# A transformer block with a routed feed-forward: row tiles turned by DMA transposes instead of TensorE, with deeper look-ahead

## The chip, the cores and the metric

The kernel runs on one core of a Trainium2 chip. The metric is the device time of one execution in microseconds. Its engines are TensorE (PE), VectorE (DVE), ScalarE (ACT), GpSimd (POOL) and SyncE (SP, which here only issues DMAs).

## What is computed

`x` is [32, 128, 512]. Each of the 32 batches first gets an attention of its 8 heads over a context, then 4096 token rows of 512 pass a feed-forward with one shared expert and 8 routed ones, two for each token:

```python
x = x + xcond(_layernorm(x), ctx, ctx, itok)          # 8 heads, 512 x 512 scores, one log-length scale
h = _layernorm(x).reshape(-1, 512)
shared = silu(h @ shared_gate_w) * (h @ shared_up_w) @ shared_down_w      # 512 -> 256 -> 512
top_val, top_idx = jax.lax.top_k(h @ router_w, 2)                         # 8 experts
probs = zeros.at[arange(T)[:, None], top_idx].set(sigmoid(top_val))
xin = probs.T[:, :, None] * h[None]
gate, up = split(einsum('etd,edf->etf', xin, gate_up_w))                   # 512 -> 2 * 256
out = x + shared + einsum('eti,eid->etd', silu(gate) * up, down_w).sum(0)
```

## The kernel before

Everything is laid out by hand: each engine has one instruction stream in order, and semaphores tie them together. `attention` runs batches b = -1 to 31 in 16 steps each; beside its own work its engines load the gate, up and down weights, take their norms (`square_weight`, `sum_weight`, `weight_norm`), and POOL scales and splits them into an f16 high and low half (`convert`, chunks of 512 columns). Its result x2 goes to `x2_dram` tile by tile, the last ones after the attention (`finish`).

`feed_forward` (from L905 on) then works on tiles of 128 rows. Matrix products of f32 precision are three f16 products of high and low halves (`WHOLE`: high x high, high x low, low x high), so gate_up is 12 matmuls of 512 columns (L1759 in the shared stage, L1838 in the experts) and down is 6 (L1779, L1857). All of these contract over the model dimension, so a tile must first be turned: rows on partitions become columns.

Stage one, route and shared expert, is a loop of 32 + LEAD = 41 steps. Step s turns tile s: ACT norms its rows into `xn` (L1576), PE turns them with four f32 transposes into PSUM (`turn`, L1730), ACT copies the result to `xt_32` for the router (L1590) and its f16 high half to `xt` (L1600), DVE subtracts for the low half (`low`, L1353). PE multiplies with the f32 router (L1747), DVE takes the two best of 8 (`top`). Tile j = s - LEAD gets gate_up, silu, hidden, two transposes of the hidden tile (`turn_hidden`, L1769), down, and DVE adds into x2 (`accumulate`, L1382), which SP writes to `out`. Every four tiles POOL scatters the tokens' entries (token, value, scale, shift: 16 bytes) to their expert's list in `list_dram` (`list_tokens`, L1246, eight DMAs a group), once also 16 pad scatters (`list_pads`, L1236). It computes the rows' scales two tiles at a time (`scale_rows`, L1174 to L1180), AHEAD = 4 steps ahead, and scales and splits the experts' down weights (`scale_of`, `low_part` L1227) with ACT. At the end the list is read back (`load_list`, `list_ids`, `turn_list`, `read_list`).

Stage two, the experts, takes TILES = 71 tiles. POOL gathers 128 rows of x2 by index (`gather`, L1289), ACT norms them with listed scale and shift (`norm_rows`, L1648), PE turns them (L1730), ACT and DVE make the halves, PE does gate_up_expert, turn_hidden and down_expert, ACT scales the result (`copy_y`, L1666) and POOL adds it to `out` by an accumulating indirect DMA (`add_y`, L1308). An add waits for the one before last, and at the first and last tile of an expert for the last too. The order on PE in a pass is gate_up(i), turn(i + 1), down(i - 1), turn_hidden(i). Gathers run five tiles ahead, x2 loads six.

## Time and profile before

| | |
|---|---|
| three runs | 1312.29, 1309.60, 1312.11 us; median 1312.11 |
| profiled execution | 1310.46 us, span of its instructions 1308.7 us, mean granted clock 0.966 |
| PE / DVE / ACT / POOL busy | 1185.7 (91%) / 895.7 (68%) / 917.0 (70%) / 848.4 (65%) us |
| DMA | 181.72 MB in 129356 packets, mean 139 GB/s |

Busy time is an average over three parts with different limits: the attention (to about 743 us), the route with the shared expert (to about 971 us) and the experts. The page's 40 slices are 32.7 us each. Where a stage's own pace is wanted, the timeline of one tile tells it, and the waits of an engine tell who holds it.

### The profile page before, as it was taken

What the parts mean: (1) busy time and instruction counts of PE and PEld (TensorE: products, weight loads), DVE (VectorE), ACT (ScalarE), POOL (GpSimd) and SP (SyncE); (2) the same over time, 40 slices, a digit from 0 to 9 for tenths busy, and PEclk for the clock granted to TensorE, in tenths of its full rate; (3) what the DMA queues carried; (4) which work ended last, traced back from release to release, by engine and by line L of the source; (5) the groups of instructions that cost most, each with busy time, mean ns of one, the idle gap of its engine ahead of it and who ended that gap; (6) DMA issues with size and microseconds to landing.
All of it is one profiled execution on the core that took longest, in us unless ns stands there. A gap on an engine that the chain in (4) does not pass through costs nothing.

```text
span 1308.7 us, 26993 instructions
## 1 busy us (share of the span) xinstructions
PE 1185.7 (91%) x9144; PEld 497.0 (38%) x9153; DVE 895.7 (68%) x1411; ACT 917.0 (70%) x1361; POOL 848.4 (65%) x1110
## 2 busy tenths in 40 slices
PE   2888999999999989999999877989999999999996
PEld 0222222223222322332323354555555555555553
DVE  6987899899989979999999464656643333333332
ACT  1686798899989878889888843657345555556553
POOL 6455566885699898999982266468525555555553
PEclk9998899999999989999999857999999999999998
DMA  4377755465555555655554661332135666666665
GB/s 128 101 242 228 218 161 160 141 179 152 168 143 178 151 163 142 184 155 168 171 143 124 185 222 33 94 86 66 50 107 98 121 117 111 120 112 119 124 115 73
DMA packets 129356, 181.72 MB, mean 139 GB/s; under 512 B 29950, under 2 KB 63742, under 8 KB 129224
## 3 DMA queue, kind: packets, MB, share of 16 engines
q1 hardware_dynamic: 110632, 142.26, 36.9%
q0 software_dynamic: 18592, 37.73, 16.4%
q8 instruction: 79, 1.29, 0.4%
q14 instruction: 53, 0.43, 0.1%
HBM read 109.15 MB, written 70.24 MB: 137 GB/s over the span
## 4 chain that ended last, share of the span: by engine, by line
PE 44%; DMA 19%; issue 11%; POOL 10%; ACT 7%; DVE 4%; SPq 3%; POOLq 1%; ACTq 0%; DVEq 0%
PE o_ps L758 16%; DMA out_dram<-f_x,ids_all 15%; PE score_ps L739 8%; PE score_ps L720 8%; PE f_gu_ps L1759 4%; ACT probs L636 4%; PE f_down_ps L1779 3%; PE f_plan_ps L1747 2%; DVE neg_max L567 2%; ACT o_sb L643 2%; POOL f_x_first L1289 2%; SPq L262 1%; DMA stack<-nm_rows 1%; POOL list_dram L1236 1%; PE turn_ps L697 1%
## 5 line engine op out<-in xcount | busy, mean ns | idle before, releaser
L567 DVE TENSOR_REDUCE neg_max<-score_ps 128x2 f32<-128x1024 f32 x512 | 606.8, 1213 | 68.0 <-PE score_ps L720 63.6
L636 ACT ACTIVATE probs<-score_ps 128x1024 f32<-128x1024 f32 x512 | 522.1, 1023 | 97.4 <-PE score_ps L739 90.6
L758 PE MATMUL o_ps<-probs,v_t 128*32 128x256 f32 x4096 | 334.0, 398 | 18.3 <-ACT o_sb L643 16.6
L720 PE MATMUL score_ps<-stack 48*128 48x512 f16 x1024 | 205.9, 399 | 42.9 <-DMA stack<-split_dram 27.4
L739 PE MATMUL score_ps<-stack 50*128 50x512 f16 x1024 | 203.2, 393 | 7.8 <-DMA stack<-nm_rows 6.1
L1308 POOL DMA_INDIRECT out_dram<-f_x,ids_all x71 | 112.4, 1583 | 133.9 <-ACT f_x L1666 64.1
L1838 PE MATMUL f_gu_ps<-gate_up,f_xt 128*128 x852 | 195.5, 379 | 0.0
L758 PEld LDWEIGHTS o_ps<-probs,v_t 128*32 128x32 f32 x4096 | 83.0, 108 | 160.4 <-issue 152.4
L739 PEld LDWEIGHTS score_ps<-stack 50*128 50x128 f16 x1024 | 49.2, 93 | 207.3 <-issue 114.1
L1377 DVE TENSOR_TENSOR f_hid_t<-f_ht_ps,f_hid_t 128x256 f16<-128x256 f32 x103 | 43.7, 424 | 118.1 <-ACT f_hid_t L1617 118.1
L1516 DVE SCALAR_TENSOR_TENSOR f_hid<-f_gu_ps,up_scale_all,f_gate 128x256 f32<-128x256 f32 x71 | 34.3, 483 | 129.9 <-ACT f_gate L1657 129.9
L1838 PEld LDWEIGHTS f_gu_ps<-gate_up,f_xt 128*128 128x128 f16 x852 | 83.3, 98 | 84.5
L1857 PE MATMUL f_down_ps<-f_down,f_hid_t 128*128 x426 | 103.5, 379 | 0.6 <-ACT f_hid_t L1617 0.6
L720 PEld LDWEIGHTS score_ps<-stack 48*128 48x128 f16 x1024 | 51.2, 94 | 138.0 <-ACT probs L636 73.6
L1657 ACT ACTIVATE f_gate<-f_gu_ps,gate_scale_all 128x256 f32<-128x256 f32 x71 | 33.7, 475 | 88.2 <-PE f_gu_ps L1838 88.2
L1759 PE MATMUL f_gu_ps<-gate_up,f_xt 128*128 128x512 f16 x384 | 91.9, 391 | 0.0
L1289 POOL DMA_INDIRECT f_x_first<-x_dram,ids_all x71 | 69.7, 982 | 31.3 <-issue 16.4
L1648 ACT ACTIVATE f_xn<-f_x_first,x_shift_all,x_scale_all 128x512 f32<-128x512 f32 x71 | 57.5, 810 | 40.0 <-DMA f_x_first<-x_dram,ids_all 39.8
L427 POOL TENSOR_SCALAR nm_scaled<-neg_max 128x16 f32<-128x16 f32 x64 | 16.7, 260 | 98.1 <-DVE neg_max L567 98.1
L1246 POOL DMA_INDIRECT list_dram<-p_entry,p_slot x64 | 63.0, 985 | 25.2 <-issue 17.8
L1617 ACT ACTIVATE f_hid_t<-f_ht_ps 128x256 f16<-128x256 f32 x103 | 38.7, 376 | 45.6 <-PE f_ht_ps L1769 45.3
L413 POOL TENSOR_SCALAR q_norm<-x_in,moments,q_scale 128x512 f32<-128x512 f32 x31 | 64.4, 2079 | 0.0
(248 smaller groups left out, 1613.1 us busy)
## 6 DMA issues: line engine op xcount, KB each, us to landing
stack<-split_dram SPq DMA_DIRECT2D x384, 64.0 KB, 2.3
split_dram<-split_sb SPq DMA_DIRECT2D x64, 256.0 KB, 3.6
o_dram<-o_sb SPq DMA_DIRECT2D x128, 128.0 KB, 4.0
x_in<-in_x_dram SPq DMA_DIRECT2D x32, 256.0 KB, 3.6
ctx_sb<-in_ctx_dram SPq DMA_DIRECT2D x32, 256.0 KB, 3.9
gate_up<-in_L_ffn_gate_up_w_dram SPq DMA_DIRECT2D x8, 1024.0 KB, 6.7
num<-o_dram SPq DMA_DIRECT2D x32, 256.0 KB
x_again<-in_x_dram SPq DMA_DIRECT2D x32, 256.0 KB
```

The costliest lines, as they stand in the source:

```text
L413: nc.gpsimd.tensor_scalar(q_norm[:, :], x_in[:, p], moments[:, 0:1], q_scale[:, 1:2], ALU.subtract, ALU.mult).then_inc(q_normed, 1)
L567: nc.vector.tensor_reduce(neg_max[:, t % 2, pair // 2, :, column_of:column_of + 1], score_ps[:, (2 * n) % SCORE_RING], AX.X, ALU.max, nega ...
L636: nc.scalar.activation(probs[:, n % PROBS_RING], score_ps[:, slot], ACT.Exp, scale=1.0 / SCORE_SCALE)\
L720: last = nc.tensor.matmul(score_ps[:, (2 * n) % SCORE_RING, half], stack[rows, t % 2, 0, pair, g * P:(g + 1) * P], stack[rows, t % 2, 1, p ...
L739: last = nc.tensor.matmul(score_ps[:, (2 * (n + STEPS) + 1) % SCORE_RING, half], stack[rows, t % 2, 1, pair, g * P:(g + 1) * P], stack[row ...
L758: last = nc.tensor.matmul(o_ps[row:row + SLOT, cols], v_t[:, t % 2, g, 2 * pair + half, :], probs[:, n % PROBS_RING, half, q * L // 2:(q + ...
L1246: G.indirect_dma_start(out=entries, out_offset=bass.IndirectOffsetOnAxis(ap=slot[:, g, k, r:r + 1], axis=0), in_=entry[:, GROUP * g + r, k ...
L1289: G.indirect_dma_start(out=rows_at(i), out_offset=None, in_=x_rows, in_offset=bass.IndirectOffsetOnAxis(ap=keep["ids"][:, i:i + 1], axis=0))\
L1308: G.indirect_dma_start(out=out_rows, out_offset=bass.IndirectOffsetOnAxis(ap=keep["ids"][:, i:i + 1], axis=0), in_=y_at(i), in_offset=None ...
L1759: last = nc.tensor.matmul(gu_ps[:, j % 2], xt[:, j % XT_RING, x_part, c], chunk_16(w16, E * DC + c, w_part), start=(x_part + w_part + c == ...
L1838: last = nc.tensor.matmul(gu_ps[:, j % 2], xt[:, j % XT_RING, x_part, c], w16[:, bass.ds(start, 2 * F)], start=(x_part + w_part + c == 0), ...
L1857: last = nc.tensor.matmul(down_ps[:, j % 2], hid_t[:, j % 2, h_part, c], down_16[:, bass.ds(start, D)], start=(h_part + w_part + c == 0), ...
```

## The change

Rows are no longer turned by PE. For each tile, ACT norms the rows (`norm_rows`) and writes the f16 high half beside the low half that DVE subtracts, both in row order, to `rows` (128 x 1024 f16); SP turns this in one DMA transpose from SBUF to SBUF into `xt` and also writes it to a new `rows_dram`. The experts gather from `rows_dram` (2 KB a row, as before) and SP turns the gathered tile by a DMA transpose; their norm, copies and subtraction are gone, and the list entries lose scale and shift (ENTRY 4 to 2). The router's weights are scaled and split like the others (one more group and chunk), and its product becomes three f16 products on `xt`. The first three tiles' rows are made by DVE in the attention's last batch. The steps stay 41, but the shared tiles are spread over them (`TILE_AT`: 23 in the first 32 steps, 9 in the last 9). Buffers: x2 ring 17 to 20, xt ring 10 to 12; x2 loads eight steps ahead, gathers eight tiles ahead, scales five. The weight loads of down are spread over every second step, `finish` over steps 1, 4, 6, 8. PE's order in the experts is gate_up(i), turn_hidden(i - 1), down(i - 2).

The core of the diff; renamings and buffers moved between `first_buffers` and `later_buffers` are left out:

```diff
-GROUP_CHUNKS = (DC, FC) + (DC,) * E
+GROUP_CHUNKS = (DC, FC) + (DC,) * E + (1,)
...
+            if b == B:
+                ffn["first_turns"](sp)
...
+            if b == B - 1:
+                ffn["first_scales"](pool)
...
+                    ffn["first_rows"](dve)
...
-LEAD = 9
-X_RING = 17
+HOLD = 9
+FFN_STEPS = B + HOLD
+SHARED_BY = tuple((s + 1) * (B - HOLD) // B if s < B else s + 1 - HOLD for s in range(FFN_STEPS))
+TILE_AT = tuple(n - 1 if n > (SHARED_BY[s - 1] if s else 0) else None for s, n in enumerate(SHARED_BY))
+X_RING = 20
 X_FIRST = 6
+X_AHEAD = 8
+X_SEMS = 10
+G_AHEAD = 8
 G_RING = X_FIRST
 Y_RING = 3
-AHEAD = 4
+AHEAD = 5
+ROW_AHEAD = 2
+ROW_RING = 3
 VALUES = 5
-XT_RING = 10
+XT_RING = 12
+XT_FIRST = 3
+XT_SEMS = G_RING
...
-D_FROM = 12
+D_FROM = 16
 D_STEP = D_FROM + D_CHUNKS // 2
-LIST_STEP = B + LEAD - 3
-ENTRY = 4
+LIST_STEP = B + HOLD - 3
+FINISH_AT = (1, 4, 6, 8)
+ENTRY = 2
...
+    def turned(eng, j):
+        eng.wait_ge(xt_loaded[j % XT_SEMS], 16 * (j // XT_SEMS + 1))
+
+    def turn_rows(sp, t):
+
+        if t < XT_FIRST:
+            sp.wait_ge(first_steps, 3 * (t + 1))
+        else:
+            sp.wait_ge(row_low, t - XT_FIRST + 1)
+        if t == XT_FIRST:
+            sp.wait_ge(before["w_low_done"], W_CHUNKS)
+            sp.wait_ge(before["o_written"], 64 * B)
+        if t >= XT_RING:
+            sp.wait_ge(gu_done, t - XT_RING + 1)
+        sp.dma_start_transpose(out=xt_at(t), in_=rows[:, t % ROW_RING]).then_inc(xt_loaded[t % XT_SEMS], 16)
+        sp.dma_start(rows_dram[t], rows[:, t % ROW_RING]).then_inc(rows_written[t % ROW_RING], 16)
+
+    def first_turns(sp):
+        for t in range(XT_FIRST):
+            turn_rows(sp, t)
...
+        def turn_gathered(i):
+            j = B + i
+            sp.wait_ge(gathered[i % G_RING], 16 * (i // G_RING + 1))
+            sp.wait_ge(gu_done, j - XT_RING + 1)
+            sp.dma_start_transpose(out=xt_at(j), in_=gathered_at(i)).then_inc(xt_loaded[j % XT_SEMS], 16)
+
         sp.wait_ge(before["pv_done"], STEPS * B)
-        for s in range(B + LEAD + 2):
-            if live(s + X_FIRST):
-                load_x2(sp, s + X_FIRST)
-            if s % 2 == 1 and s < 8:
-                finish(s // 2)
-            if live(s - 2, E):
-                sp.dma_start(down_in[:, s - 2], down_w[s - 2].rearrange("(c p) n -> p c n", p=P))\
+        for t in range(X_FIRST, X_AHEAD):
+            load_x2(sp, t)
+        for s in range(FFN_STEPS):
+            j = TILE_AT[s]
+            if live(s + X_AHEAD):
+                load_x2(sp, s + X_AHEAD)
+            if live(s + ROW_AHEAD) and s + ROW_AHEAD >= XT_FIRST:
+                turn_rows(sp, s + ROW_AHEAD)
+            if s in FINISH_AT:
+                finish(FINISH_AT.index(s))
+            if s % 2 == 0 and live(s // 2, E):
+                sp.dma_start(down_in[:, s // 2], down_w[s // 2].rearrange("(c p) n -> p c n", p=P))\
                     .then_inc(down_loaded, 16)
-            if live(s - LEAD - 1):
-                write_out(s - LEAD - 1)
+            if j is not None and live(j - 3):
+                write_out(j - 3)
+        write_out(B - 3)
+        for i in range(TILES):
+            turn_gathered(i)
+            if i in (1, 2):
+                write_out(B - 3 + i)
...
-        for m in range(X_FIRST // 2):
-            scale_rows(m)
         shared_scales()
-        residual(B - 2)
         low_parts = iter(range(D_CHUNKS))
-        for s in range(B + LEAD):
-            if s % 2 == 1 and live(s + AHEAD) and s + AHEAD > X_FIRST:
-                scale_rows((s + AHEAD) // 2)
-            if s == X_FIRST - AHEAD + 1:
+        for s in range(FFN_STEPS):
+            if (s + AHEAD) % 2 == 1 and live(s + AHEAD) and s + AHEAD > X_FIRST:
+                scale_rows(pool, (s + AHEAD) // 2)
+            if s == FINISH_AT[0] + 1:
+                residual(B - 2)
+            if s == FINISH_AT[1] + 1:
                 residual(B - 1)
...
-                pool.wait_ge(normed, B + i - G_RING + 1)
+                turned(pool, B + i - G_RING)
             G.indirect_dma_start(
-                out=rows_at(i), out_offset=None, in_=x_rows,
+                out=gathered_at(i), out_offset=None, in_=all_rows,
                 in_offset=bass.IndirectOffsetOnAxis(ap=keep["ids"][:, i:i + 1], axis=0))\
-                .then_inc(rows_loaded[i % G_RING], 16)
...
-        for i in range(G_RING - 1):
+        for i in range(G_AHEAD):
             gather(i)
         for i in range(TILES):
+            if i + G_AHEAD < TILES:
+                gather(i + G_AHEAD)
             add_y(i)
-            if i + G_RING - 1 < TILES:
-                gather(i + G_RING - 1)
...
+    def first_rows(dve):
+
+        for t in range(XT_FIRST):
+            high, low = rows[:, t, 0:D], rows[:, t, D:]
+            dve.wait_ge(rstd_ready, t // 2 + 1)
+            if t >= XN_RING:
+                dve.wait_ge(first_steps, 3 * (t - XN_RING + 1))
+            nc.vector.tensor_scalar(xn[:, t % XN_RING], x2_at(t), norms[:, t, 0, 0:1], norms[:, t, 0, 1:2],
+                                    ALU.mult, ALU.add).then_inc(first_steps, 1)
+            dve.wait_ge(first_steps, 3 * t + 1)
+            nc.vector.tensor_copy(high, xn[:, t % XN_RING]).then_inc(first_steps, 1)
+            dve.wait_ge(first_steps, 3 * t + 2)
+            nc.vector.tensor_tensor(low, xn[:, t % XN_RING], high, ALU.subtract).then_inc(first_steps, 1)
...
+        def norm_rows(t):
+            act.wait_ge(rstd_ready, t // 2 + 1)
+            n = t - XT_FIRST
+            if n < XN_RING:
+                act.wait_ge(first_steps, 3 * XT_FIRST)
+            else:
+                act.wait_ge(row_low, n - XN_RING + 1)
+            nc.scalar.activation(xn[:, t % XN_RING], x2_at(t), ACT.Identity,
+                                 bias=norms[:, t, 0, 1:2], scale=norms[:, t, 0, 0:1]).then_inc(row_normed, 1)
+
+        def high_rows(t):
+            act.wait_ge(row_normed, t - XT_FIRST + 1)
+            turned(act, t - ROW_RING)
+            act.wait_ge(rows_written[t % ROW_RING], 16 * (t // ROW_RING))
+            nc.scalar.activation(rows[:, t % ROW_RING, 0:D], xn[:, t % XN_RING], ACT.Copy).then_inc(row_high, 1)
...
+        def router(t):
+            turned(pe, t)
             if t == 0:
+                pe.wait_ge(before["w_low_done"], W_CHUNKS)
                 pe.wait_ge(before["nm_copied"], 2 * B)
                 pe.wait_ge(before["v_copied"], B)
                 pe.wait_ge(before["w_normed"], len(GROUP_CHUNKS))
             if t == 1:
+                pe.wait_ge(before["o_copied"], 2 * B)
+            if t >= 2:
+                pe.wait_ge(top_steps, 2 * (t - 1))
+            if t % GROUP == 2 and t > GROUP:
+                pe.wait_ge(slots_done, t // GROUP)
+            if t == GROUP + 2:
+                pe.wait_ge(pads_done, 1)
+            if t == D_STEP + 2:
+                pe.wait_ge(d_normed, 2)
+            for x_part, w_part in WHOLE:
+                for c in range(DC):
+                    last = nc.tensor.matmul(logits_of(t), xt_at(t)[:, x_part * DC + c],
+                                            keep["router_16"][:, w_part, c * E:(c + 1) * E],
+                                            start=(x_part + w_part + c == 0), stop=(x_part == 1 and c == DC - 1))
+            last.then_inc(logits_done, 1)
...
+        of_last = []
+        for i in range(TILES + 2):
+            j = B + i
             if i < TILES:
                 gate_up_expert(i, this)
-            of_next = None
+                of_last.append(this)
             if i + 1 < TILES:
-                of_next = owner(i + 1)
-                turn(B + i + 1)
-            if i == 0:
-                down(B - 1)
+                this = owner(i + 1)
+            if i <= TILES:
+                turn_hidden(j - 1)
+            if i < 2:
+                down(j - 2)
             else:
-                down_expert(i - 1, of_last)
-            if i < TILES:
-                turn_hidden(B + i)
-            of_last, this = this, of_next
+                down_expert(i - 2, of_last.pop(0))
```

## Rows read from the trace of the kernel before

**Rows 1.** The page's slices: busy tenths of PE, POOL, granted clock, DMA share.
```profile
PE   2888999999999989999999877989999999999996
...
POOL 6455566885699898999982266468525555555553
PEclk9998899999999989999999857999999999999998
DMA  4377755465555555655554661332135666666665
```

**Rows 2.** Busy us by stage: window, PE PEld DVE ACT POOL, clock, DMA share, GB/s.
```profile
743.00:758.00 15.00, 11.56 (x56) 9.64 (x52) 6.97 (x32) 8.51 (x16) 4.18 (x8) 0.58 0.71 213
758.00:775.00 17.00, 11.34 (x53) 9.89 (x53) 11.38 (x55) 7.07 (x12) 9.14 (x13) 0.50 1.03 361
...
970.00:1294.00 324.00, 323.06 (x1706) 175.64 (x1705) 114.87 (x215) 189.19 (x353) 174.21 (x135) 1.00 0.63 113
```

**Rows 3.** Timeline, an expert tile on PE: start us, us, line, operation.
```profile
1057.46 0.60 PE L1730 MATMUL f_plan_ps<-ident,f_xn 128*128 128x128 f32 x4
...
1057.89 1.46 PE L1857 MATMUL f_down_ps<-f_down,f_hid_t 128*128 x6
...
1062.00 0.60 PE L1730 MATMUL f_turn_ps<-ident,f_xn 128*128 128x128 f32 x4
```

**Rows 4.** Timeline, a step with router and shared tile on PE.
```profile
823.89 0.95 PE L1747 MATMUL f_plan_ps<-router,f_xt 128*128 128x8 f32 x8
824.70 1.46 PE L1779 MATMUL f_down_ps<-shared_down,f_hid_t 128*128 128x512 f16 x6
...
829.24 0.95 PE L1747 MATMUL f_plan_ps<-router,f_xt 128*128 128x8 f32 x8
```

**Rows 5.** Timeline, shared steps without rows, and the first expert matmul.
```profile
953.67 2.75 PE L1759 MATMUL f_gu_ps<-gate_up,f_xt 128*128 128x512 f16 x12
...
957.78 2.75 PE L1759 MATMUL f_gu_ps<-gate_up,f_xt 128*128 128x512 f16 x12
...
971.64 2.75 PE L1838 MATMUL f_gu_ps<-gate_up,f_xt 128*128 x12
```

**Rows 6.** Timeline of POOL: first and last list scatter, the list's load.
```profile
768.15 1.26 POOL L1246 DMA_INDIRECT list_dram<-p_entry,p_slot  x1 [0.64 <-issue]
...
946.30 0.96 POOL L1246 DMA_INDIRECT list_dram<-p_entry,p_slot  x1 [0.30 <-issue]
950.42 0.95 POOL L1256 DMA_INDIRECT f_listed<-list_dram,p_row_u  x1 [3.15 <-DMA list_dram<-p_entry,p_slot]
```

**Rows 7.** POOL's waits from 768 to 947.3 us: total, times, longest.
```profile
POOL f_base L1174 <- DVE f_moments L1331: 27.7, 7, 5.7
...
POOL list_dram L1246 <- DVE p_slot L1424: 7.3, 1, 7.3
```

**Rows 8.** PE's longest wait from 743 to 971 us.
```profile
PE f_plan_ps L1747 <- ACT f_xt L1590: 15.5, 9, 9.6
```

**Rows 9.** DMA queues and issues from 1000 to 1280 us, the last figure us to landing.
```profile
q0 software_dynamic: 13959, 32.73, 65.8%
...
out_dram<-f_x,ids_all POOLq DMA_INDIRECT x63, 4.9
f_x_first<-x_dram,ids_all POOLq DMA_INDIRECT x62, 4.3
```

**Rows 10.** The software queue from 960 to 975 us, five gathers alone.
```profile
q0 software_dynamic: 400, 1.31, 30.1%
```

**Rows 11.** The hardware queue from 760 to 775 us, plain loads.
```profile
q1 hardware_dynamic: 2981, 5.61, 102.3%
```

**Rows 12.** The software queue from 782 to 799 us, pad scatters.
```profile
q0 software_dynamic: 448, 0.03, 2.7%
```

**Rows 13.** Timeline of POOL, an add to the output.
```profile
1062.82 1.58 POOL L1308 DMA_INDIRECT out_dram<-f_x,ids_all  x1 [2.62 <-DMA out_dram<-f_x,ids_all]
```

**Rows 14.** Timeline of SP's queue: the attention's last write, four transfers.
```profile
743.80 1.76 SPq L278 DMA_DIRECT2D o_dram<-o_sb  x4
```

442 lines of the change are left out of this document (185 added, 257 removed).

## Prediction

> **What bounds the kernel now.** I read the page's slices first: PE is near nine tenths everywhere but in the slices around 740 to 800 us, where its clock falls to 0.5 and the DMA engines fill [rows 1]. The busy time by stage then separates three parts [rows 2]: the attention up to 743 us, the feed-forward's route and shared expert up to 971.6 us (first L1838 matmul, [rows 5]), and the experts' 71 tiles up to 1294 us, after which 14.7 us of tail are left. In the expert stage PE is busy for 323.06 of 324 us at full clock: PE sets the pace. A tile there is read off the timeline [rows 3]: turn to turn is 1062.00 - 1057.46 = 4.54 us, of which the four f32 transposes of the rows are 1057.89 - 1057.46 = 0.43 us. In the shared stage a step is 829.24 - 823.89 = 5.35 us, with 824.70 - 823.89 = 0.81 us of f32 router in it [rows 4]; a step without rows to turn or route is 957.78 - 953.67 = 4.11 us [rows 5].
>
> But 32 steps of 5.35 are 171 us and the stage takes 228. Two views say where the rest goes. Nine steps run before the first gate_up (LEAD = 9), with a clock of 0.58 and 0.50 [rows 2]. And POOL: from its first list scatter at 768.15 to its last at 946.30 + 0.96 it has 179 us, of which only 27.7 + 7.3 = 35 us are waits for DVE [rows 6, 7]. Its own chain (64 token scatters and 16 pad scatters of 0.96 us with 0.30 between them, the row scales, the down scales and low halves) is thus 144 us. It is what stops PE in mid stage, since the scales of rows 12 and on are queued behind the 16 pad scatters: PE waits 15.5 us, 9.6 of it at once, for the copies of the turned rows [rows 8].
>
> **The change, part by part.** The sum is made against the profiled execution: span 1308.7 us, its run 1310.46 (1.8 us around the span); the median of the three runs shown is 1312.11, 1.7 above it.
>
> 1. Experts, PE: turn(B + i) goes. 71 x 0.43 = 30.5 us, all on the path, since PE never idles there. New order: gate_up(i), turn_hidden(i-1), down(i-2). hidden(i) then has a whole gate_up (2.6 us) to be ready, so no new wait of PE on DVE. A tile is 4.54 - 0.43 = 4.11 us, as in [rows 5].
>
> 2. Experts, ACT and DVE: norm_rows, high_xt and low go. They were hidden behind PE, worth nothing. The gathered rows come already normed and split, with the same 2 KB a row; the gather's DMA cost stays.
>
> 3. Experts, DMA: a transpose of 128 x 1024 f16 (256 KB) from SBUF to SBUF for each tile, on SP's queue. This is the unknown. The DMA engines are taken for 65.8% of 280 us with 62 gathers and 63 adds [rows 9]: 0.658 x 4.54 = 2.99 us of all 16 engines per tile. The five gathers alone cost 0.301 x 15 / 5 = 0.90 us each [rows 10], so an add costs 2.09. Call the transpose T. Up to T = 4.11 - 2.99 = 1.12 us the experts stay PE bound; above it the tile is 2.99 + T, and T = 1.55 gives the whole gain of part 1 back. The trace has no transpose. Its nearest row by size is the plain transfer: 2981 packets of 5.61 MB at 102.3% of 15 us, 0.72 us for 256 KB [rows 11]. The other end is the price by pieces: 448 small packets cost 0.027 x 17 x 16 / 448 = 16 ns each [rows 12], a 1.9 KB packet 82 ns [rows 11], so a straight line between them puts 25 ns on 256 B. In 256-byte pieces (1024 of them) T would be 1024 x 0.025 / 16 = 1.6 us, in 32-byte pieces (8192 at 16 ns) 8.2 us. So T lies between 0.72 and 8.2. I take 1.0, nearer the plain transfer, because source rows of 2 KB are what that row moves; that gives 3.99 us of DMA in a tile of 4.11. Below nothing it can't be: it is new traffic. At 97% full I allow 0.1 us a tile for collisions.
>
> The Trainium skill (DMA: Bandwidth & Descriptors, section "Latency and other measured facts") has a measured 261 GB/s for a transpose; by that T would be 1.0 us, an estimate. VectorE: DVE Perf Modes, "The three transpose paths", speaks against the change: 390 ns for a 128x128 bf16 on TensorE against 1309 ns through the DMA crossbar. No run so far shows either.
>
> 4. Adds to the output: an add takes 4.9 us from issue to landing [rows 9], and the tiles at an expert's border wait for the one before. Two serial adds in a row (4.9 and the next issue, against 4.11) put y some 3 us behind; Y_RING = 3 lets it be 12.3 - 5 = 7 us behind before PE waits. Taken at nothing; it costs where landing passes some 7 us, that is, if the DMA engines saturate. POOL's own work per tile is 1.58 for the add [rows 13], about 1.0 for the gather, taken from the list's load, 0.95 [rows 6], and two gaps of 0.3: 3.2 us, which fits 4.11. New before each add is gather(i + 8), which waits until tile i + 2 is turned; behind it stand the add and so copy_y and PE's down. By then PE has done gate_up(i + 2), which needed the same tile: nothing, unless transposes are what is late.
>
> 5. Route and shared, PE: turn (0.43) goes; the router becomes 12 f16 matmuls in place of 8 f32 passes of 0.10 us: between 0.6 and 1.2 us, I take 0.8. A step is 4.11 + 0.8 = 4.9, or 0.8 where TILE_AT is None; in all 32 x 4.9 = 157 us if nothing waits. The nine leading steps without gate_up are now spread, so PE works from about 744 us on and the 0.5 clock should not return for long.
>
> 6. The same, rows: first_scales, first_stats and first_rows are done in the attention's last batch (about 5 us of DVE, which has no row maxima left there), and three transposes are issued ahead of write_o(B-1), which waits for ACT until 743.8 anyway [rows 14]. What is queued behind them on SP is that write and the finish chain of x2; later transposes wait for o_written. A plain transfer takes SP 1.76 / 4 = 0.44 us to issue [rows 14], hence per step about 2 us for a load, a transpose, a write of rows_dram and a write of out. That is nothing while T's issue is below 2 us. The rows' norm and two halves on ACT and DVE run two steps ahead of PE, so they are beside it. ACT's high_rows now waits for the transpose and the write of three tiles earlier, with silu queued behind it; at three steps of some 4 us against 3 to 5 us of landing that is nothing too.
>
> 7. The same, DMA: per row tile one more write (0.72 to 0.9) and T; over the stage 32 x (0.75 load + 0.75 write + 1.0) + 32 x 0.75 out + 12 for the down weights, some 116 us of about 190. Hidden on average. In the first 20 us it is full today [rows 2]; spreading the down loads over 15 steps takes that away.
>
> 8. POOL: nothing of the 144 us is removed. The list's entries are 8 bytes instead of 16, but the scatters' count and their 1.26 us stay. So POOL is late next. Token scatters can start at about 767 us, as before (step 6, behind residual(B-1) in either version); 767 + 144 + some 4 us of waits puts the last at 915. From there the tail of the plan: 3.2 us landing, 2.2 of list load [rows 6], some 3 to land, 2 of ids and turn, 10.4 us in all, then three steps of PE less the gate_up already done, 9.7 us, against gather and transpose (0.97 + 4.3 + 3, beside it): the first expert tile at 915 + 20 = 935, and 938 with clock lost while PE waits for the list. Against 971.6: -33.6 us (bounds -20 if early steps wait for transposes, -42 if POOL never waits).
>
> Weight preparation: one more small chunk (router) and one more norm column, in the attention, where POOL is at half load or less from the slice at 687 us on [rows 1]: nothing.
>
> Sum: 938 + 71 x 4.11 (291.8) + 71 x 0.1 (7.1) + 14.8 tail + 1.8 = 1253.5 against 1310.5; referred to the median, 1255. With 2 us for crowded DMA engines in the first steps (part 7) I write 1257.
>
> **The rivals.**
> - **DMA becomes the experts' bound, but the sum stays a gain.** T = 1.3 to 2.0 us: 71 x (2.99 + 1.6) = 326 us, 1283 in all (1275 to 1308). For it: the adds already take 2.09 us, and 256-byte pieces give 1.6. Against: the plain row. The gain of the shared stage alone is then left.
> - **Slower: the transposes cost over 2.03 us each.** From 938 + 71 x (2.99 + T) + 16.6 + 1.7 = 1312, T = 2.0 is where it turns. At T = 2.5 it is 1345, at 4.7 (64-byte pieces at 18 ns) 1500, at 8.2 1750; the place is DMA time per expert tile, and SP's queue if the transposes go one after another. For it: 16 ns for any packet, however small. Against: nothing in the trace moves 256 KB so slowly. By the figure of 1309 ns for each of 8 blocks in the Trainium skill (VectorE: DVE Perf Modes, "The three transpose paths"), an estimate of 10.5 us a tile, it would be 1900.
> - **Only the experts gain.** If the shared stage still ends at 970, since PE waits for transposes behind o_written, loads and finish on SP: 1257 + 33 = 1290; inside the first rival's range and counted with it.
> - **The change doesn't reach PE.** Both gains eaten: within 0.2% of 1312.
>
> **How the numbers follow.** Forecast (1238 to 1275) 0.43; DMA bound but faster (1275 to 1309) 0.20; no change 0.03; T from 2.03 to 2.9 (1315 to 1375) 0.17; T above that 0.17. A measurement can tell 0.2%, 2.6 us. Faster 0.63, same 0.03, slower 0.34. The range of 8 in 10 goes from 1238 to 1375 and leaves out the expensive transposes; the likeliest case's own is 1238 to 1275.
>
> **What would show it.** Right: expert tiles of 4.1 to 4.2 us on PE's timeline with PE over 95% busy, DMA share near 0.9, the first expert matmul near 938, POOL's last list scatter near 915 with under 10 us of waits. Wrong: PE waiting for DMA into f_xt, in the experts (T over 1.12), or on SP's queue; DVE or ACT waiting for rows_written; an add's landing over 7 us and ACT waiting in copy_y for it; a first expert matmul still near 970.

## The result, and the profile after

The changed kernel takes 1365.18 us (median of 4 runs, 1360.53 to 1369.34) against 1311.70 (median of 4, 1309.6 to 1312.29) of the kernel before: 1.041 times as long, 95% interval 1.0387 to 1.0427. The forecast was 1257, so it is slower where a gain was written. The profiled execution took 1363.2 us, its span is 1361.5 and its mean granted clock 0.936.

The slices of the page after, of 34.0 us each, answer to [rows 1]:

```profile
PE   2888998999999989999998644575777999999994
POOL 6356557965988899999923372436633566565653
PEclk9998999999899999999999867678888999999997
DMA  4377755555546455655646999998246999999995
```

The row of DMA stands at 9 from 749 to 919 us, and under it PE falls to between 4 and 7 tenths, with a clock of 0.6 to 0.8. The windows of the same kernel (columns: window, its length, busy time of PE, PEld, DVE, ACT and POOL with counts, clock, DMA share, GB/s) answer to [rows 2]:

```profile
743.00:760.00 17.00, 11.14 (x97) 5.07 (x90) 6.45 (x30) 8.71 (x14) 1.30 (x4) 0.78 1.01 276
760.00:800.00 40.00, 26.57 (x176) 12.18 (x174) 26.02 (x107) 13.49 (x24) 24.15 (x31) 0.84 1.15 220
800.00:850.00 50.00, 21.49 (x113) 9.21 (x113) 14.34 (x58) 7.81 (x14) 19.54 (x26) 0.67 1.20 97
900.00:950.00 50.00, 31.91 (x217) 15.41 (x214) 22.81 (x94) 22.41 (x48) 27.38 (x43) 0.80 1.02 136
950.00:1000.00 50.00, 39.27 (x213) 18.92 (x214) 29.78 (x109) 23.61 (x46) 35.59 (x34) 0.86 0.36 79
1050.00:1300.00 250.00, 243.71 (x1176) 118.54 (x1177) 47.28 (x116) 80.70 (x174) 146.22 (x114) 0.99 1.04 181
```

From 800 to 850 us the 16 DMA engines have a share of 1.20 and move 97 GB/s; from 743 to 760 they moved 276 GB/s with a share of 1.01. They are busy and carry little. Between 950 and 1000 us their share is 0.36, and in the experts (last row) PE is busy for 243.7 of 250 us.

PE's timeline in the experts (start, duration, engine, line, operation, operands) answers to [rows 3] and holds the first matmul of the first expert tile:

```profile
1033.18 5.30 PE L1865 MATMUL f_gu_ps<-gate_up,f_xt 128*128 x12 [5.97 <-DMA f_xt<-f_x_first]
...
1103.53 2.75 PE L1865 MATMUL f_gu_ps<-gate_up,f_xt_first 128*128 x12
1106.12 0.38 PE L1798 MATMUL f_ht_ps<-ident,f_hid 128*128 128x128 f32 x2
1106.34 1.46 PE L1884 MATMUL f_down_ps<-f_down,f_hid_t 128*128 x6
1107.63 2.75 PE L1865 MATMUL f_gu_ps<-gate_up,f_xt_first 128*128 x12
```

A tile takes 1107.63 - 1103.53 = 4.10 us, where 4.11 was predicted (4.54 before). But the first one starts at 1033.18 instead of 938 (971.64 before, [rows 5]). So the route and shared expert lost 61.5 us. From the first expert matmul to the end of the span it takes 328.3 us (337.1 before): the experts gained 8.7 us, not the 30.5 that 71 tiles of 0.43 us would give.

POOL's timeline there (first and last list scatter, load of the list, first gather) answers to [rows 6]:

```profile
779.46 1.26 POOL L1310 DMA_INDIRECT list_dram<-p_entry,p_slot  x1 [0.64 <-issue]
...
997.92 0.96 POOL L1310 DMA_INDIRECT list_dram<-p_entry,p_slot  x1 [0.30 <-issue]
1011.20 0.94 POOL L1321 DMA_INDIRECT f_d_staged<-list_dram,p_row_u  x1 [12.32 <-DMA list_dram<-p_entry,p_slot]
...
1020.81 1.03 POOL L1353 DMA_INDIRECT f_x_first<-rows_dram,ids_all  x1 [7.46 <-DVE ids_all L1577]
```

The scatters run from 779.5 to 998.9 us, 219 us (179 before), and the load of the list then waits 12.32 us for the last of them to land, where it waited 3.15 [rows 6]. Who waits, in the shared stage and after it (total, times, longest), answers to [rows 7, 8]:

```profile
POOL f_base L1228 <- DVE f_moments L1395: 84.1, 9, 15.8
PE f_plan_ps L1774 <- DMA f_xt<-f_rows: 29.6, 6, 7.5
PE f_vals_ps L1774 <- DMA f_xt<-f_rows: 24.5, 5, 12.5
ACT f_rows L1660 <- DMA rows_dram<-f_rows: 24.5, 6, 8.0
PE f_plan_ps L1774 <- DMA f_xt_first<-f_rows: 22.7, 4, 8.7
PE f_gu_ps L1865 <- DMA f_xt<-f_x_first: 13.3, 7, 6.0
```

PE's router waits 29.6 + 24.5 + 22.7 us for transposes, POOL 84.1 us for the moments of rows whose x2 is late (31.7 before). Between the first list scatter and the last (779.4 to 998.9 us) POOL's waits for others are these, with 0.8 us more for `d_norm`:

```profile
POOL f_base L1228 <- DVE f_moments L1395: 66.2, 7, 13.0
POOL f_down L1291 <- ACT f_down L1698: 10.0, 4, 3.0
```

So POOL's own chain takes 219.4 - 77.0 = 142.4 us, near the 144 of before; its waits have grown. The DMA view of 820 to 940 us (queue: packets, MB, share; then issues: count, size, median us to landing) shows how late the transfers are:

```profile
q1 hardware_dynamic: 23677, 16.64, 116.7%
rows_dram<-f_rows SPq DMA_DIRECT2D x16, 256.0 KB, 12.1
f_x<-x_dram SPq DMA_DIRECT2D x7, 256.0 KB, 15.2
f_xt<-f_rows SPq DMA_TRANSPOSE x11, 14.3
```

Landings of 12 to 15 us, all on SP's queue. Its issue of a transpose, 1.24 to 1.37 us when alone, takes up to 11 us here (SP's timeline):

```profile
807.30 11.21 SPq L1131 DMA_TRANSPOSE f_xt_first<-f_rows  x1
```

The view of 760 to 778 us, just ahead of the first list scatter, has the same traffic and none of this:

```profile
q1 hardware_dynamic: 6453, 5.03, 100.5%
f_x<-x_dram SPq DMA_DIRECT2D x4, 256.0 KB, 5.4
rows_dram<-f_rows SPq DMA_DIRECT2D x4, 256.0 KB, 3.7
f_xt<-f_rows SPq DMA_TRANSPOSE x4, 6.1
```

What begins at 779.46 are the scatters of 8-byte entries. The prediction had put their smaller size at nothing (part 8). That was the first theory (W); the rival (T) was that transposes, at some 1045 packets of about 250 B each, fill the engines by themselves.

### The profile page after: what moved, and what is told of

It reads as the page before. It is cut to its first block, busy times and chain, and to the rows that moved or that the text cites. A ratio compares the mean times of both kernels' runs of the same rounds, so it can differ in the third digit from the quotient of the medians.

```text
span 1361.5 us, 26140 instructions
## 1 busy us (share of the span) xinstructions
PE 1144.2 (84%) x8868; PEld 429.1 (32%) x8868; DVE 845.7 (62%) x1337; ACT 808.5 (59%) x1182; POOL 851.0 (63%) x1114
## 3 DMA queue, kind: packets, MB, share of 16 engines
q0 software_dynamic: 18560, 37.48, 14.2%
## 4 chain that ended last, share of the span: by engine, by line
PE 33%; DMA 31%; SPq 10%; POOL 8%; ACT 7%; issue 6%; DVE 4%; POOLq 0%; ACTq 0%; DVEq 0%
DMA out_dram<-f_x,ids_all 19%; PE o_ps L765 15%; PE score_ps L746 7%; PE score_ps L727 7%; SPq L1131 3%; ACT probs L644 3%; DVE neg_max L573 2%; SPq L263 2%; DMA f_xt<-f_rows 2%; ACT o_sb L651 2%; DMA rows_dram<-f_rows 2%; DMA stack<-nm_rows 1%; DMA f_xt_first<-f_rows 1%; POOL list_dram L1310 1%; SPq L279 1%
## 5 line engine op out<-in xcount | busy, mean ns | idle before, releaser
L765 PE MATMUL o_ps<-probs,v_t 128*32 128x256 f32 x4096 | 334.4, 399 | 18.2 <-ACT o_sb L651 16.5
L1865 PE MATMUL f_gu_ps<-gate_up,f_xt 128*128 x636 | 150.2, 387 | 13.3 <-DMA f_xt<-f_x_first 13.3
L1715 ACT ACTIVATE f_x<-f_down_ps,y_scale_all 128x512 f32<-128x512 f32 x71 | 48.8, 687 | 144.9 <-DMA out_dram<-f_x,ids_all 128.8
L1353 POOL DMA_INDIRECT f_x_first<-rows_dram,ids_all x71 | 69.3, 976 | 42.8 <-issue 15.2
L1865 PEld LDWEIGHTS f_gu_ps<-gate_up,f_xt 128*128 128x128 f16 x636 | 63.1, 99 | 92.4 <-issue 21.7
L1788 PE MATMUL f_gu_ps<-gate_up,f_xt 128*128 128x512 f16 x276 | 75.2, 431 | 0.0
```

The costliest lines, as they stand in the source:

```text
L765: last = nc.tensor.matmul(o_ps[row:row + SLOT, cols], v_t[:, t % 2, g, 2 * pair + half, :], probs[:, n % PROBS_RING, half, q * L // 2:(q + ...
L1353: G.indirect_dma_start(out=gathered_at(i), out_offset=None, in_=all_rows, in_offset=bass.IndirectOffsetOnAxis(ap=keep["ids"][:, i:i + 1], ...
L1788: last = nc.tensor.matmul(gu_ps[:, j % 2], xt_at(j)[:, x_part * DC + c], chunk_16(w16, E * DC + c, w_part), start=(x_part + w_part + c == ...
L1865: last = nc.tensor.matmul(gu_ps[:, j % 2], xt_at(j)[:, x_part * DC + c], w16[:, bass.ds(start, 2 * F)], start=(x_part + w_part + c == 0), ...
```

## The experiments

Each was read by its first expert matmul (predicted 938, after 1033.18) and by its time beside the kernel before on the same chip. The position of that matmul is read from one execution, the profiled one.

### The size of a list entry

```diff
-ENTRY = 2
+ENTRY = 4
...
+        G.memset(entry[:, :, :, 2:ENTRY], 0.0)
```

> The changed kernel with one thing undone: a list entry is padded to 16 bytes again (ENTRY = 4, the upper two words zero), so that each scatter writes 16 bytes a row as in the kernel before; transposes, order and look-ahead stay. Theory W (a scatter of 8-byte entries slows every DMA beside it): the DMA queues recover, the first expert matmul comes near 950 instead of 1033 us, the run takes 1275 to 1300 us. Theory T (the 1024-packet transposes on the same queue as the plain transfers are what fills the DMA engines in the shared stage): nothing changes, 1360 to 1370 us.

Measured: 1308.71 us (1301.55 to 1310.27) against 1311.91, ratio 0.9952 (0.9924 to 0.998); first expert matmul at 982.5. Two unused floats in each entry, twice the bytes to scatter, take 56 us away in time and 51 in position. The changed kernel and this one were not timed side by side, and equal kernels have differed by up to 17 us between chips (below), so the size is only good to that. Theory T, with no change, is out; but W had wanted 950 and 1275 to 1300 us, so the entries are about half of the 95 us by which the position missed the forecast. The stage is still crowded: from 800 to 850 us the DMA share stays at 1.18 (1.20 in the changed kernel), but 167 GB/s are moved in place of 97. The opposite edit on the kernel before, which has no transposes:

```diff
 # in the kernel before
-ENTRY = 4
+ENTRY = 2
...
-            V.tensor_copy(entry[:, tiles, :, 2:4], norms[:, tiles].broadcast_to([P, GROUP, TOP, 2]))
...
-            V.tensor_copy(keep["x_scale"][:, :], listed_ps[:, 2])
+            V.memset(keep["x_scale"][:, :], 1.0)
```

> The kernel before with 8-byte entries (ENTRY = 2). Scale and shift are no longer listed; the experts' norm takes a constant instead, so this part of the result is left out, with the same instructions. Theory W: plain transfers beside the scatters take two to four times as long as before, and since the shared stage has DMA to spare (share 0.33) the run grows by only 5 to 40 us, with transfers of 256 KB landing in 5 to 12 us instead of 3. Theory T: no change, 1308 to 1314 us.

Its experts' rows are normed with a constant scale. One run: 1341.7 us, first expert matmul at 1000.40 against 971.64. So 8-byte entries cost 29 us where no transpose runs. The views of 845 to 875 us of the two kernels, before first, then with 8-byte entries:

```profile
q1 hardware_dynamic: 1583, 2.88, 32.1%
out_dram<-f_x SPq DMA_DIRECT2D x6, 256.0 KB, 2.4
```

```profile
q1 hardware_dynamic: 921, 1.67, 35.7%
out_dram<-f_x SPq DMA_DIRECT2D x3, 256.0 KB, 7.5
```

```profile
983.54 0.94 POOL L1256 DMA_INDIRECT f_listed<-list_dram,p_row_u  x1 [11.91 <-DMA list_dram<-p_entry,p_slot]
```

SP's packets, plain loads and writes in both, cost 0.357 x 30 x 16 / 921 = 186 ns each with 8-byte scatters beside them, 0.321 x 30 x 16 / 1583 = 97 ns with 16-byte ones; a write of `out` lands after 7.5 instead of 2.4 us, while a load of x2 into `f_x` stays at 2.8 (2.9 before). The price isn't even: from 780 to 945 us as a whole a packet costs 153 against 104 ns, but from 800 to 850 there is no difference (109 and 110). And the load of the list waits 11.91 us for the last scatter, as in the changed kernel.

```diff
-ENTRY = 4
+ENTRY = 3
```

> entry16 with list entries of 12 bytes (ENTRY = 3) instead of 16. With 8 bytes the time is 1365 us, with 16 bytes 1309. If the price goes with the size of the packet, 12 bytes lie in the middle (1330 to 1345 us); if 16 bytes or a whole 16-byte place are what matters, 12 bytes cost as much as 8 (1355 to 1375); if it is two entries in a row (bank or line shared) that matters, it could be anything between. The first expert matmul is at 1033.2 with 8 bytes and 982.5 with 16.

One run, 1332.24 us, first expert matmul at 1001.8: between the two. The wait of the list's load for the last scatter:

```profile
979.37 0.94 POOL L1322 DMA_INDIRECT f_d_staged<-list_dram,p_row_u  x1 [8.35 <-DMA list_dram<-p_entry,p_slot]
```

That wait is 12.3 us at 8 bytes, 8.35 at 12, 3.06 at 16 (entry16). The packets of SP's queue from 800 to 900 us, a similar mix in the three, cost 114, 85 and 63 ns. The price falls as the entry grows.

### What a transpose costs in the shared stage

```diff
-        sp.dma_start_transpose(out=xt_at(t), in_=rows[:, t % ROW_RING]).then_inc(...)
+        sp.dma_start(xt_at(t).rearrange("p c t -> p (c t)"), rows[:, t % ROW_RING]).then_inc(...)
```

> The changed kernel with 8-byte entries, but the 32 tiles of route and shared expert are copied to f_xt by a plain transfer of the same 256 KB instead of a transpose, so logits, choices and shared products are of rows that aren't turned (left out: the turning of these tiles). Theory T: the stage is free of congestion, first expert matmul near 945 us, run 1270 to 1285 us. Theory W: it stays slow while scatters run; fewer packets make it milder, first expert matmul at 980 to 1030 us, run 1310 to 1360 us.

In these kernels router and shared expert multiply rows that are not turned. With 8-byte entries: 1334.77 us (one run), first expert matmul at 1003.29, 30 us earlier than in the changed kernel. What is taken away is the price of a transpose over a plain copy, not the transfer itself.

> entry16 (16-byte list entries) with one more edit: in the route the transpose of each row tile is a plain 256 KB copy from SBUF to SBUF, so router and shared gate_up multiply rows that are not turned (that part of the computation is changed; the experts are as in entry16). It is the fourth cell beside after, plain_copy and entry16, and is read against entry16, whose first expert matmul starts at 982.5 us. Theory A, DMA crowding: the 44 us by which entry16 still ends the shared stage later than the predicted 938 come from the DMA time of the transposes; with 8-byte entries the same edit took 30 us, so here 20 to 27, first expert matmul at 955 to 962, median 1282 to 1290 us. Theory B, POOL's chain: what is left is the late first scatter (784 against 768) and POOL's waits between scatters; the transposes are then worth 5 to 10 us, first expert matmul at 973 to 978, median 1299 to 1304.

1292.57 us (1285.5 to 1297.55), ratio 0.9873 (0.9842 to 0.9905), first expert matmul at 960.58; theory A (DMA crowding) held by the position, and its time was missed by 2.6 us.

### POOL's low halves of the down weights

In entry16, from 900 to 983 us, DMA is no longer crowded (share 0.24 between 900 and 950), and still PE waits:

```profile
ACT f_d_staged L1694 <- POOL f_down L1292: 21.8, 13, 7.8
DVE f_rows L1432 <- ACT f_rows L1661: 15.4, 2, 9.9
PE f_plan_ps L1820 <- DVE p_either L1480: 12.7, 1, 12.7
```

ACT's scaling of the down weights waits for POOL's subtractions, which stand behind the list scatters; `high_rows` is queued behind it on ACT, DVE's `low` waits for that, and PE's `rank` waits for DVE's choices behind it. The kernel before has the same tie, with 7.8 us of such waits. The edit moves `low_part` from POOL to the end of DVE's steps:

```diff
-            G.tensor_tensor(chunk_16(down_16, n, 1), d_staged[:, n % 2], chunk_16(down_16, n, 0), ALU.subtract)
+            V.tensor_tensor(chunk_16(down_16, n, 1), d_staged[:, n % 2], chunk_16(down_16, n, 0), ALU.subtract)
```

> entry16 with the low halves of the experts' down weights (16 subtractions of 1.14 us) taken from POOL to DVE, at the end of DVE's steps. In entry16 ACT waits 21.8 us between 900 and 983 us for these subtractions, which stand behind POOL's list scatters, and PE waits 12.7 us at once for the rows that ACT then makes late. Theory B, POOL's chain sets the end of the stage: its chain is 18 us shorter (16 x 1.14), the last list scatter goes from 957 to about 938, first expert matmul at 962 to 966, median 1289 to 1294 us. Theory A, DMA crowding sets it: the first expert matmul stays at 977 to 984, median 1303 to 1310.

1293.32 us (1291.1 to 1299.14), ratio 0.9879 (0.9843 to 0.9915), first expert matmul at 968.3, near theory B's 962 to 966. The edit does two things at once: it loosens ACT's tie to POOL, and it takes 16 subtractions, 18.2 us, off POOL's own chain. Which of them counts was not separated. Both this run and plain16 were compared with entry16 from another chip, so all were run again as a 2 x 2, side by side on one chip:

> First cell of a 2 x 2 on one chip: entry16 again (16-byte entries, transposes by DMA, low halves on POOL). In the earlier calls these kernels came on different chips, and low_on_dve16 gave 1293 us on one and 1277 on another with the kernel before at 1311.6 and 1309.1; so the differences between them have to be read within one call. Expected 1300 to 1310 us, first expert matmul at 975 to 983.

> Second cell: plain16 again (the route's transposes are plain copies, so router and shared expert multiply rows that are not turned). If the transposes' DMA time in the shared stage is a cause of its own, 12 to 22 us below cell_16; if the earlier 22 us was the chip's, under 6.

> Third cell: low_on_dve16 again (low halves of the down weights on DVE). If POOL's chain is a cause of its own, 12 to 25 us below cell_16; if the chip made the difference, under 6.

> Fourth cell: both edits. If crowded DMA engines and POOL's chain delay the same end one after the other, the gains add: 25 to 40 us below cell_16, first expert matmul at 938 to 950, near the predicted 938. If they cover each other (POOL waits because the transfers are late), the gain is that of the larger edit plus at most 5 us. The route multiplies rows that are not turned, as in the second cell.

| | 16-byte entries | and plain copies | and low halves on DVE | both |
|---|---|---|---|---|
| median, us | 1308.94 | 1297.77 | 1293.52 | 1285.67 |
| range, us | 1301.97 to 1314.93 | 1289.82 to 1300.40 | 1286.85 to 1296.47 | 1283.97 to 1288.49 |
| ratio to before | 0.9974 | 0.9898 | 0.9866 | 0.9806 |
| its interval | 0.9949 to 0.9998 | 0.9864 to 0.9931 | 0.9835 to 0.9897 | 0.9775 to 0.9837 |
| first expert matmul | 979.68 | 963.73 | 965.44 | 950.77 |

By the position the gains add: 16.0 and 14.2 us alone, 28.9 together (30.2 if they added in full). By the medians they are 11.2 and 15.4 alone and 23.3 together. That is just under the 25 that was the mark for gains that add, and above the 20.4 of the rival in which one covers the other; the plain copies alone, with 11.2, missed their mark of 12. So each edit takes away time of its own, and nearly all of it adds. Part of what the position gains is lost later: from the first expert matmul to the end the last cell takes 331.4 us, the first one 323.2, and PE waits 7.2 us there for DVE's `hidden` (2.5 in the first). POOL's timeline of the last cell:

```profile
779.17 1.26 POOL L1306 DMA_INDIRECT list_dram<-p_entry,p_slot  x1 [0.64 <-issue]
...
927.29 0.94 POOL L1317 DMA_INDIRECT f_d_staged<-list_dram,p_row_u  x1 [4.84 <-DMA list_dram<-p_entry,p_slot]
```

The first scatter is still at 779.2 where 767 was taken: behind the last residual, whose broadcast of `rden_rows` lands late (POOL waits 7.6 us at once for it; 8.2 at once before).

### The transpose in the experts, doubled

```diff
+            sp.dma_start_transpose(out=rows_t[:, i % ROW_RING], in_=gathered_at(i)).then_inc(twice[i % ROW_RING], 16)
```

> entry16 with every gathered tile of the experts transposed twice, the second time into a buffer that nobody reads; the shared stage is unchanged, the result too. It prices a transpose at the point where the prediction priced it: accounted DMA time per expert tile goes from 2.57 + 1.89 = 4.46 us to 6.35. If the accounted time is what the 16 engines can give (shares up to 1.2 were seen), the tile is 5.3 to 6.3 us and the whole 1390 to 1460 us. Rival: the accounted time of a transpose is mostly waiting inside the queue, the engines have room, and the tile stays near 4.10 to 4.3, the whole below 1325 us.

One run, 1389.3 us, 0.7 under the lower edge of the first case; the rival (below 1325) falls. From the first expert matmul (978.28) to the end of the span (1387.6) it takes 409.3 us, cell_16 323.2: 86.1 / 71 = 1.21 more a tile, 5.3 us on the mean. The DMA view of the changed kernel, then of this one, both 1050 to 1300 us:

```profile
q0 software_dynamic: 12666, 29.62, 58.7%
q1 hardware_dynamic: 61673, 15.31, 44.6%
out_dram<-f_x,ids_all POOLq DMA_INDIRECT x57, 5.8
f_xt<-f_x_first SPq DMA_TRANSPOSE x45, 5.1
```

```profile
q0 software_dynamic: 9870, 23.14, 52.7%
q1 hardware_dynamic: 92378, 22.94, 68.4%
f_x_first<-rows_dram,ids_all POOLq DMA_INDIRECT x45, 7.5
```

A transpose costs 0.446 x 250 / 59 = 1.89 us of the 16 engines. In the changed kernel the two queues' shares sum to 1.03 and PE keeps its pace; with twice the transposes they sum to 1.21 and PE waits. The same 1.20 stands in the crowded windows of the changed kernel. So an accounted share of 1.0 is no limit. If the 16 engines are what limits at 1.21, a transpose has room up to about 1.21 x 4.10 - 2.57 = 2.4 us, an estimate from these rows. That it is the engines isn't shown: SP issues without a pause here (39 transfers hold it for all of 1100 to 1200 us, 2.07 us in the median against 1.3 when alone), and a limit of that one queue would look the same.

### Only the experts turned by DMA

The kernel before, with its route and shared expert as they were, and expert tiles gathered from x2, normed by ACT, split into row-order halves and turned by SP:

```diff
 # in the kernel before, per expert tile
-            turn(B + i + 1)
+            sp.dma_start_transpose(out=xt_at(j), in_=rows[:, i % 3]).then_inc(xt_loaded[...], 16)
```

> The kernel before with only the experts' tiles turned by DMA: rows are gathered from x2 and normed by ACT as before, split in row order, and turned by a DMA transpose from SP; PE order, lists (16-byte entries), route and shared stage stay. By the gain of part 1 of the prediction (0.43 us a tile, 71 tiles) 1280 to 1288 us. If the transposes in the experts cost as much DMA time as their packets say (1.9 us beside 2.99 us of gather and add, more than 4.11), the tile should be 4.5 us or more and the run 1305 to 1330 us.

1323.48 us (1319.0 to 1333.05) without the profiled execution, which was the longest with 1339.36; ratio 1.0098 (1.0065 to 1.013). 1280 to 1288 was hoped for; the time lies in the 1305 to 1330 written for the case that transposes, gathers and adds take more DMA time than a tile has. Its waits in the experts:

```profile
ACT f_xn L1683 <- DMA f_x<-x_dram,ids_all: 48.2, 18, 7.1
POOL out_dram L1332 <- DMA out_dram<-f_x,ids_all: 68.2, 16, 10.8
PE f_down_ps L1894 <- ACT f_hid_t L1649: 35.9, 21, 6.1
```

ACT, which still norms here, is held by late gathers, and `high_hidden` behind it holds PE for 35.9 us. The DMA share from 1050 to 1300 us is 1.09, and the gathers land after 6.6 to 7.5 us (5.0 in the changed kernel). Two readings remain: norming and splitting the gathered tile in the experts holds ACT, or the DMA engines are what is short. The runs don't separate them, and the rows are from the longest execution, so they give no size.

### Ways out that gave nothing

All tiles from 3 on turned by PE in the route, eight f16 transposes into one PSUM bank, all router results in the other:

> entry16 with the route's tiles 3 to 31 turned by PE: eight f16 transposes a tile into one PSUM bank, copied out by DVE for odd tiles and ACT for even ones, one step ahead; tiles 0 to 2 and all expert tiles stay with the DMA transposes. The rows are still written for the gathers. It adds to PE 29 x 8 transposes, an estimate of 0.5 us a tile from the 128-column hidden transposes, some 15 us in all, and takes 29 x 1.9 us of DMA time away. Theory A, DMA crowding: first expert matmul at 960 to 970, median 1287 to 1297 us. Theory B, POOL's chain: DMA landings fall but POOL still ends its scatters at 945 to 957, first expert matmul at 972 to 985, median 1298 to 1312.

1305.23 us (1300.83 to 1314.67), ratio 0.9939 (0.9918 to 0.996), first expert matmul at 982.8. DMA's share fell from 1.18 (entry16) to 0.67 from 800 to 850, and the position stayed at entry16's 982.5, as theory B had it. PE waited for DVE in its place:

```profile
PE f_plan_ps L1791 <- DVE f_top_idx L1453: 15.4, 7, 6.3
```

Then low_on_dve16 with the last residual behind the first four scatters (and the rows of tile 10 held on SP until the attention's last result is there, an edit not shown):

```diff
-            if s == FINISH_AT[1] + 1:
+            if s == GROUP + 2:
                 residual(B - 1)
```

> low_on_dve16 (first expert matmul 968.3 us, median 1293) with the last batch's residual moved on POOL behind the first four list scatters instead of ahead of them. In low_on_dve16 POOL waits 9.85 us for the landing of rden_rows and then computes for 5 us before its first scatter at 783.5, while the slots are ready at 770. Theory B, POOL's chain sets the end of the stage: the wait is now partly covered by four scatters (5 us), so the last scatter and the first expert matmul come 4 to 6 us earlier, 962 to 964, median 1287 to 1290 us. Theory A, DMA crowding sets it: nothing is gained, first expert matmul at 966 to 970, median 1291 to 1296.

1301.37 us (1295.69 to 1311.42), ratio 0.994 (0.9912 to 0.9968); the first scatter came at 773.3 instead of 783.5, the last no sooner, first expert matmul at 968.6. Theory A held by the position (the time was above its 1291 to 1296): an earlier first scatter gained nothing. And scatter_first16 with only the odd tiles on PE:

> scatter_first16 with the odd tiles from 5 on (14 of them) turned by PE in the route: eight f16 transposes into one PSUM bank, copied out by DVE; the even ones stay with the DMA. In pe_turns16 all tiles went this way, and all router results had to share one bank with PE waiting 15.4 us for DVE's top values; here the two banks of the router stay. It takes 14 x (1.9 - 0) = 27 us of DMA time out of the stage, half of what all transposes cost. Theory A, DMA crowding: plain16 gained 22 us by paying 0.72 for 1.9 us 29 times (34 us of DMA time), so here up to 17 us, first expert matmul 10 to 17 us before scatter_first16. Theory B, POOL's chain is what is left: 0 to 5 us before it.

1305.5 us (1297.73 to 1311.03), ratio 0.9947 (0.9909 to 0.9984), first expert matmul at 980.6, 12 us later than in scatter_first16, where both theories had it earlier or unchanged. PE waited 26.4 us for DVE's `top` (`f_vals_ps` <- `f_top_idx`), since this kernel has a turn wait until DVE has read the logits that lie in its bank. What the transposes took from the DMA engines came back as a wait between PE and DVE.

### The best version

```diff
-ENTRY = 4
+ENTRY = 8
...
-            for k in range(1, ENTRY):
+            for k in range(1, 2):
```

To make room for the longer entries, entry32 also moves some buffers, keeps one buffer of squares in place of two, and has POOL's list load wait for four early writes of `out`; those edits are left out here.

> low_on_dve16 with list entries of 32 bytes (ENTRY = 8; the blank rows are written in more pieces, the list is read back into free x2 slots). 8, 12 and 16 bytes gave a first expert matmul at 1033, 1002 and 982 us. If the price of a scattered packet goes on falling with its size, 32 bytes bring it 10 to 20 us below low_on_dve16 (968 us), to 948 to 958, median 1278 to 1287 us. If 16 bytes are already as cheap as a packet gets, what crowds the stage there is the transposes and the row traffic, and nothing is gained: first expert matmul at 965 to 972, median 1290 to 1298.

> The same kernel as low_on_dve16, beside entry32 on the same chip. It tells what the scatter between runs of such a crowded kernel is: the first look had 1291 to 1299 us; expected 1290 to 1299 again, 0.9 to 1.6% below the kernel before.

Side by side on one chip: entry32 1271.96 us (1264.71 to 1276.75), ratio 0.9708 (0.9675 to 0.974), low_on_dve16_again 1276.53 (1274.73 to 1283.82), ratio 0.9769 (0.9741 to 0.9797). First expert matmuls at 951.4 and 957.0. The expected 10 to 20 us didn't come, nor did "nothing": 5.6 us in position, 4.6 in the medians, with ranges that overlap. The list's load waits 2.0 us instead of 3.0. From 850 to 900 us the DMA share is 0.77 against 0.87, and from 800 to 900 SP's packets cost 43 ns against 53 and loads of x2 land after 4.4 to 4.7 us against 7.8 to 9.8. So the price still falls beyond 16 bytes, while little of it reaches the end of the stage. entry32 beats the kernel before by 2.9%. And the same low_on_dve16 kernel took 1293.3, 1293.5 and 1276.5 us on three chips, while the kernel before stayed within 1309.1 to 1311.8 beside it: this crowded kernel differs between chips or hours by up to 17 us, more than most of these edits are worth, and is best compared side by side.

## Why the prediction was wrong

**The step that failed is part 8**: "The list's entries are 8 bytes instead of 16, but the scatters' count and their 1.26 us stay. So POOL is late next", and with it parts 6 and 7, in which rows, SP's issues and DMA are "hidden". POOL's own time per scatter did stay (0.96 + 0.30), and its whole chain with it (142.4 us for 144). What failed is the "some 4 us of waits" in its sum 767 + 144 + 4: they were 77.0, since with 8-byte scatters the transfers that feed the rows came late. By steps:

| step | predicted | measured |
|---|---|---|
| 1, expert tile on PE | 4.11 us | 4.10 |
| 3, T | 1.0 us of 16 engines (bounds 0.72 to 8.2) | 1.89, landing 5.1 |
| 3, room for T | up to 1.12 us | at least the 1.89 it took |
| 3, gather and add | 2.99 us | 0.587 x 250 / 57 = 2.57 |
| 4, landing of an add | 4.9 us | 5.8; no wait of PE |
| 5, router | 0.8 us | 0.44 to 0.48 |
| 8, first scatter, end of the last | 767, 915 | 779.5, 998.9 |
| 8, waits of POOL between them | 4 us | 77.0 |
| 8, landing of the last scatter | 3.2 us | 12.3 |
| first expert matmul | 938 | 1033.2 |
| first expert matmul to the end | 313.7 | 328.3 |

In the prediction's own terms the 95.2 us at the first expert matmul are 12.5 of a late first scatter, 73.0 of waits of POOL beyond the 4, -1.6 of its chain, and 11.3 from the last scatter to that matmul, 9.1 of them the landing. The experiments price two causes behind them. Entries of 8 bytes instead of 16 are 1033.2 - 979.7 = 53.5 us (50.7 against the other run of entry16), good to the spread between chips: with 16 bytes POOL's waits fall to 30.8 us and the landing to 3.6. Transposes in place of plain copies are 16.0 us more, side by side: POOL waits 16.0 us, and its first scatter comes 4.7 us sooner. That leaves some 26 us open. The 14.2 us of the low halves must not be counted here: the prediction's 144 us hold these subtractions, and a kernel without them does less than it had summed. Of the 26, the trace of the plain cell shows 9 us of a late first scatter and 12 of waits beyond the 4; no run took them away, and in scatter_first16, where the first scatter came sooner, the end of the stage did not follow.

**Parts 1, 2 and 4: the pace was right, not the whole gain.** In the experts a tile takes 4.10 us and no DMA wait holds it for long, so the 0.43 us of PE's turns are gained tile by tile. But from the first expert matmul to the end 313.7 us were allowed and 328.3 passed, so 8.7 us are left of the 23.4 that were to be gained there. What is seen of it: 7.3 us of waits of later tiles for their transposes, the first gate_up after its wait (5.30 us for 2.75), and the end. From the last gate_up's end to the end of the span it takes 24.2 us (15.0 before): three downs follow it in the new order (two before), and ACT waits 3.7 and 4.9 us there for adds to land. The term for the tail, 14.8, was the kernel before's.

**Part 3 was right by two errors.** T is near the 1.6 us that the straight line between packet sizes gave for 256-byte pieces, which the prediction had worked out and then passed over for 1.0. By its own rule (2.99 + T against 4.11) the tile should then have been 4.9 us, and the first rival (1275 to 1308) with T = 1.3 to 2.0 should have held. It didn't: the accounted shares may pass 1.0, as the 1.03 here with PE at its pace shows. So the 4.11 us came out by luck. The slower rival gave the sign and even the range (1315 to 1375), but its place, DMA time per expert tile, was wrong: PE hardly waits there. The range of 8 in 10 (1238 to 1375) contained the time only through that rival, which is luck too.

The Trainium skill (DMA: Bandwidth & Descriptors, section "Specifications") says that a transfer below 512 B makes the DMA engine read, modify and write, and that it is short of the line rate. The runs agree that such small writes are dear, but not that 512 B is what matters here: 8 and 16 bytes are both far below it and differ by 53 us. No run shows the reading and modifying. Its figure for transposes, 261 GB/s (section "Latency and other measured facts"), would make T 1.0 us, an estimate; measured are 256 KB in 1.89 us of the engines' accounted time, 139 GB/s, beside other traffic.

**What stays open:** why an 8-byte write is dearer than a 16-byte one, and why in before_entry8 the price shows only from about 850 us on. The scatter's own packets have 2% of the engines' time in the records (q0 in the window of 820 to 940 us), and the price shows on the packets of the other queue. Entries of 8 bytes with a free place of 8 bytes behind each were not tried.

## What to carry to other kernels

Cutting the bytes of a scattered packet can cost more than it saves: before shrinking an entry, price the scatter's neighbours and its own landing, not only the issuing engine. A stage that is near the DMA engines' limit needs its latencies read (x2 load, row write, transpose, in one chain), since "hidden on average" said nothing of a chain of three landings per tile. A sum for an engine's chain needs its waits as much as its work: POOL's work was right to 2 us, its waits were off by 73. And an engine "off the path" (here POOL) can hold the path through an in-order queue that feeds PE, as ACT's 21.8 us of waits for it in entry16 show.

## What the runs showed of the hardware

- List scatters of 128 packets to scattered places: POOL's next instruction waits for the last one to land 11.3 to 12.3 us at 8 bytes (plain_copy, before_entry8, after), 8.35 at 12, 3.0 to 4.8 at 16, and no more than 2.0 at 32. Beside 8-byte ones, SP's plain packets cost 153 ns against 104 beside 16-byte ones over 780 to 945 us (186 against 97 from 845 to 875, no difference from 800 to 850).
- A DMA transpose of 128 x 1024 f16 from SBUF to SBUF is some 1045 packets of about 250 B in the records (61673 packets, 15.31 MB, 59 transposes), 1.89 us of the 16 engines, about 5 us to landing, 1.24 to 1.37 us of SP's issue when alone. A plain copy of the same size landed after 5.4 to 5.5 us in cell_16_plain, the transposes in its place after 8.0 to 13.0 in cell_16.
- The accounted DMA share passes 1.0: PE kept its pace at 1.03 in the experts and waited at 1.21. In the crowded route it stood at 1.20 over 50 us, up to 1.31 in one stretch of 20 us.
